# An edge pass over items of one destination block, with node products picked from SBUF

## The diff under test

- The edge pass goes over items: a tile of 128 edges together with one block of 128 destination nodes. A tile that spans two blocks stands in two items, and the edges that are foreign to an item's block go to a spare place. There are 1,616 item places, so 202 groups of 8.
- The source node's features alone are gathered (8 indirect DMAs a group, two tiles to a transposed block). The destination's half of W is multiplied once for all nodes (`node_products`, kept in SBUF: 128 x 49 x 256), and each tile picks its rows by a matmul with the one-hot of the destination within the block.
- W lies as 128 rows by 512 columns, so that one matmul of 512 columns makes the source product and the edge's part of the destination product; the one-hot matmul adds 256 columns to it.
- The edge features are loaded tile by tile at addresses from registers, once instead of twice; id rows come in 16 bits.
- out_i goes to a scratch tile instead of the row tile; VectorE works it in two halves, one for out_i and one for out_j.
- The item lists and `count_dst_blocks` move from `edge_softmax` ahead of the edge pass (`dst_items`), with the 50 counts over all edges replaced by one comparison of the tiles' first ids.

```diff
 def edge_pass(net, e):
-    GROUPS = T // (2 * G)
+    GROUPS = W // (2 * G)
...
-                sp.dma_start(in_i[q][D:2 * D, :], a["edge_t"][:, bass.ds(e0, GP)]).then_inc(ea_loaded[q], 16)
-                sp.dma_start(in_j[q][0:D, :], a["edge_t"][:, bass.ds(e0, GP)]).then_inc(ea_loaded[q], 16)
...
+                tiles = item_values(nc, sp, item[q][0:1, 0, :], T - 1)
...
+                for j in range(G):
+                    with Scratch(nc, sp):
+                        sp.dma_start(feats[q][D:2 * D, j * P:(j + 1) * P],
+                                     edge_tiles[:, bass.ds(tiles[j], 1), :].rearrange("d n e -> d (n e)")
+                                     ).then_inc(feats_loaded[q], 16)
...
                 for j in range(G):
                     pool.indirect_dma_start(
-                        out=gath[q][:, j, 0:D], out_offset=None, in_=net.h0_d,
-                        in_offset=bass.IndirectOffsetOnAxis(ap=idx_s[q][:, j:j + 1], axis=0)
-                    ).then_inc(gathered[q], 16)
-                    pool.indirect_dma_start(
-                        out=gath[q][:, j, D:2 * D], out_offset=None, in_=net.h0_d,
-                        in_offset=bass.IndirectOffsetOnAxis(ap=idx_d[q][:, j:j + 1], axis=0)
+                        out=gath[q][:, j * D:(j + 1) * D], out_offset=None, in_=net.h0_d,
+                        in_offset=bass.IndirectOffsetOnAxis(ap=idx[q][:, j:j + 1], axis=0)
                     ).then_inc(gathered[q], 16)
...
-            def out_of(q, j):
-                zj = z[j // 2 % 2][:, j % 2, :]
-                pe.matmul(zj[:, 0:OUTJ], in_i[q][:, j * P:(j + 1) * P], w_i[:, :], start=True, stop=True)
-                return pe.matmul(zj[:, OUTJ:2 * OUTJ], in_j[q][:, j * P:(j + 1) * P], w_j[:, :], start=True,
-                                 stop=True)
+            def outs(q, p, blocks):
+                pe.wait_ge(z_free, 1).then_inc(z_free, -1)
+                for t in TWO:
+                    j = 2 * p + t
+                    pe.matmul(z[p % 2][:, t, :], feats[q][:, j * P:(j + 1) * P], w[:, :], start=True, stop=False,
+                              skip_group_check=True)
+                    with Scratch(nc, pe):
+                        ins = pe.matmul(z[p % 2][:, t, OUTJ:WIDE], oh_dstT[q][:, j * P:(j + 1) * P],
+                                        products[:, bass.ds(blocks[j], OUTJ)], start=False, stop=True,
+                                        skip_group_check=True)
+                ins.then_inc(z_ready, 1)
...
+                    blocks = item_values(nc, pe, item[q][0:1, 1, :], (NBU - 1) * OUTJ)
...
+            def dst_hot(q):
+                v.wait_ge(ids_loaded[q], 48).then_inc(ids_loaded[q], -48)
+                v.tensor_scalar(oh_dstT[q][:, :], drow[q][:, :], net.part[:, 0:1], None,
+                                ALU.is_equal).then_inc(dst_onehot, 1)
...
-                        v.scalar_tensor_tensor(rk, z[k % 2][:, :, :], 0.0,
-                                               soft[k % 2][:, :].rearrange("p (t f) -> p t f", t=2),
-                                               ALU.max, ALU.add).then_inc(z_free, 1)
+                v.scalar_tensor_tensor(prod[:, :, 0:OUTJ], z[p % 2][:, :, 0:OUTJ], 0.0, soft[p % 2][:, :, 0:OUTJ],
+                                       ALU.max, ALU.add).then_inc(out_made, 1)
...
+                v.scalar_tensor_tensor(rows[q][:, tiles, 0:OUTJ], z[p % 2][:, :, OUTJ:WIDE], 0.0,
+                                       soft[p % 2][:, :, OUTJ:WIDE], ALU.max, ALU.add).then_inc(out_made, 1)
```

More of the change, by code:

```diff
@@ L26 @@
 WKS = -(-(WS + 2 * GS) // P)
+WL = WK * P
 TC = 112
 KC = T // TC
-TA = T + 2 * G
 NPAD = NB * P
@@ L279, in index_lists @@
         raw = [t.sb(f"raw{n}", [TC, KC, P], I32) for n in ("src", "dst")]
[L280 to L283, removed]
+        flt = t.sb("flt", [TC, KC, P])
+        src_u = t.sb("src_u", [P, T], U32)
+        digit = t.sb("digit", [P, T], I32)
+        lead = t.sb("lead", [TC, KC])
+        bound = t.sb("bound", [TC, NB])
+        below = t.sb("below", [TC, NB, KC])
+        count = t.sb("count", [TC, NB])
+        tiles = t.ps("tiles", [P, NB])
         tp = [t.ps(f"tp{q}", [P, 4, P]) for q in TWO]
-        loaded, low_stored = [net.sem(f"il_loaded{n}") for n in TWO], net.sem("il_low_stored")
-        low_made, rows_made = net.sem("il_low_made"), net.sem("il_rows_made")
+        loaded = [net.sem(f"il_loaded{n}") for n in TWO]
+        rows_made, counted, summed = net.sem("il_rows_made"), net.sem("il_counted"), net.sem("il_summed")
         turned, copied = net.sem("il_turned"), net.sem("il_copied")
-        chunks = [(n, k0, min(4, KC - k0)) for n in TWO for k0 in range(0, KC, 4)]
+        chunks = [(k0, min(4, KC - k0)) for k0 in range(0, KC, 4)]
         with nc.Block() as block:
@@ L308, in _ @@
                     for k in range(some):
-                        ins = pe.transpose(tp[i % 2][:, k, 0:TC], flt[n][:, k0 + k, :], net.ident[0:TC, 0:TC])
+                        ins = pe.transpose(tp[i % 2][:, k, 0:TC], flt[:, k0 + k, :], net.ident[0:TC, 0:TC])
                     ins.then_inc(turned, 1)
+                pe.wait_ge(counted, 1)
+                pe.matmul(tiles[:, :], net.ones[0:TC, :], count[:, :], start=True, stop=True).then_inc(summed, 1)
             @block.vector
@@ L321, in _ @@
-                for i, (n, k0, some) in enumerate(chunks):
-                    u = (net.src_u, net.dst_u)[n]
-                    v.wait_ge(turned, i + 1)
[L324 to L328, removed]
+                done(v.tensor_copy(lead[:, :], raw[1][:, :, 0]))
@@ new lines, in _ @@
+                done(v.tensor_scalar(bound[:, :], net.iota[0:TC, 0:NB], float(P), None, ALU.mult))
+                done(v.tensor_tensor(below[:, :, :], lead[:, None, :].to_broadcast([TC, NB, KC]),
+                                     bound[:, :].unsqueeze(2).to_broadcast([TC, NB, KC]), ALU.is_lt))
+                v.tensor_reduce(count[:, :], below[:, :, :], AX.X, ALU.add).then_inc(counted, 1)
+                for i, (k0, some) in enumerate(chunks):
+                    v.wait_ge(turned, i + 1)
+                    ins = v.tensor_copy(src_u[:, k0 * TC:(k0 + some) * TC].rearrange("p (k c) -> p k c", k=some),
+                                        tp[i % 2][:, 0:some, 0:TC]).then_inc(copied, 1)
@@ L344, in count_dst_blocks_vector @@
[L344 to L352, removed]
+                v.wait_ge(summed, 1)
@@ L355, in histogram_src @@
+                done(v.tensor_scalar(net.start_dst[:, :], tiles[:, :], float(P), -float(P // 2), ALU.mult, ALU.add))
+                done(v.tensor_scalar(net.start_dst[:, :], net.start_dst[:, :], 0.0, None, ALU.max))
 def histogram_src(net, m):
     nc = net.nc
-    net.start_src = m.sb("start_src", [P, NB])
-    net.first = m.sb("first", [P, NBU])
     GH = 16
@@ L516, in _, with node_products @@
             sp.wait_ge(rows_f.loaded, 48).then_inc(rows_f.loaded, -48)
+def node_products(net, e):
+    nc, a = net.nc, net.a
+    net.products = e.sb("products", [P, NBU, OUTJ])
+    with Mem(nc, "np") as t:
+        h = t.sb("h", [P, NBU, D])
+        wn = t.sb("wn", [D, OUTJ])
+        ht = t.sb("ht", [D, NBU * P])
+        tp = [t.ps(f"tp{q}", [D, 4, P]) for q in TWO]
+        ps = [t.ps(f"ps{q}", [P, 2, OUTJ]) for q in TWO]
+        loaded, turned, copied, done, taken = (net.sem("np_" + x) for x in ("loaded", "turned", "copied", "done", "taken"))
+        lots = [(b0, min(4, NBU - b0)) for b0 in range(0, NBU, 4)]
+        pairs = [(b0, min(2, NBU - b0)) for b0 in range(0, NBU, 2)]
+        with nc.Block() as block:
+            @block.sync
+            def _(sp):
+                sp.dma_start(h[:, :, :], node_view(net.h0_d[0:NU, :])).then_inc(loaded, 16)
+                sp.dma_start(wn[:, :], a["W"][0:D, :]).then_inc(loaded, 16)
+            @block.tensor
+            def _(pe):
+                pe.wait_ge(loaded, 32)
+                for i, (b0, some) in enumerate(lots):
+                    if i >= 2:
+                        pe.wait_ge(copied, i - 1)
+                    for k in range(some):
+                        ins = pe.transpose(tp[i % 2][:, k, :], h[:, b0 + k, :], net.ident[:, :])
+                    ins.then_inc(turned, 1)
+                pe.wait_ge(copied, len(lots))
+                for i, (b0, some) in enumerate(pairs):
+                    if i >= 2:
+                        pe.wait_ge(taken, i - 1)
+                    for k in range(some):
+                        ins = pe.matmul(ps[i % 2][:, k, :], ht[:, (b0 + k) * P:(b0 + k + 1) * P], wn[:, :], start=True,
+                                        stop=True)
+                    ins.then_inc(done, 1)
+            @block.scalar
+            def _(s):
+                for i, (b0, some) in enumerate(lots):
+                    s.wait_ge(turned, i + 1)
+                    s.copy(ht[:, b0 * P:(b0 + some) * P], tp[i % 2][:, 0:some, :].rearrange("d k e -> d (k e)")
+                           ).then_inc(copied, 1)
+            @block.vector
```

(160 more changed lines are left out.)

402 lines of the change are left out of this document (201 added, 201 removed).

## What the kernel has to compute

```python
i, j = (edge_index[0], edge_index[1])          # src, dst
x_i = x[i]
x_j = x[j]
out_i = act(jnp.concatenate([x_i, edge_attr], -1) @ W).reshape(-1, HEADS, DIM)   # act: softplus
out_j = act(jnp.concatenate([x_j, edge_attr], -1) @ W).reshape(-1, HEADS, DIM)   # W: 128 x 256
alpha = act((jnp.concatenate([out_i, out_j], -1) * att).sum(-1))
...
alpha = segment_softmax(alpha, i, N_NODES)
msg = out_j * alpha[:, :, None]
aggr = jax.ops.segment_sum(msg, i, num_segments=N_NODES)
out = aggr.mean(1) + bias
```

## Where the time went without the edit

| | |
|---|---|
| time, median of 3 | 19221.1 us (19207.5 to 19251.4) |
| the profiled execution: time, span | 19210.8 us, 19209.1 us |
| busy, share of the span | PE 37%, PE loads 28%, DVE 37%, ACT 23%, POOL 51% |
| granted TensorE clock, mean | 0.607 of full speed |
| DMA | 867780 packets, 1601.1 MB, mean 83 GB/s |

### One profiled run, no edit

The page is one execution under the profiler, slowest core; times in us unless marked ns, Lnnn a source line. Parts: engine busy times, 40 slices in busy tenths (PEclk is TensorE's granted clock), DMA queues, the critical chain, the costliest instruction groups (busy, mean ns, idle before and its releaser), DMA issues. The chain is left out here.

```text
span 19209.1 us, 142636 instructions
## 1 busy us (share of the span) xinstructions
PE 7199.3 (37%) x27704; PEld 5312.2 (28%) x27704; DVE 7150.3 (37%) x13868; ACT 4410.5 (23%) x7904; POOL 9853.7 (51%) x9676
## 2 busy tenths in 40 slices
PE   4434443433343443441000255095233242332357
PEld 3222222322222322221000155033222232222223
DVE  5444444444444544446411277102222222222221
ACT  0433343433333433331000266001000010000010
POOL 2555555555565555553777500603666646666600
PEclk8666666666666666665555566597555565555568
DMA  2333333333333333336011255083111121111136
GB/s 45 96 98 97 100 101 97 98 96 99 101 99 97 103 97 98 97 97 43 14 29 27 67 183 183 20 297 122 22 23 23 22 97 22 22 22 22 22 105 229
DMA packets 867780, 1601.13 MB, mean 83 GB/s; under 512 B 510501, under 2 KB 518669, under 8 KB 817280
## 3 DMA queue, kind: packets, MB, share of 16 engines
q1 hardware_dynamic: 435824, 1170.66, 19.1%
q0 software_dynamic: 331392, 426.19, 9.1%
q10 hardware_dynamic: 100368, 2.41, 0.6%
HBM read 1091.51 MB, written 505.30 MB: 83 GB/s over the span
## 5 line engine op out<-in xcount | busy, mean ns | idle before, releaser
L1378 POOL DMA_INDIRECT l2s_got<-rel_d,l2s_idx x3232 | 3259.3, 1008 | 2563.7 <-POOLq L1375 1600.6
L631 POOL DMA_INDIRECT rows_d<-edge_rows,edge_place x1576 | 1636.4, 1038 | 2641.0 <-POOLq L629 2171.6
L1404 PE MATMUL l2s_ps<-l2s_got,l2s_oh 128*128 128x65 f32 (+1 forms) x6464 | 1473.2, 421 | 3473.4 <-PEq L1402 2238.6
L766 DVE SCALAR_TENSOR_TENSOR edge_rows<-edge_z,edge_soft 128x1024 f32<-128x1024 f32 x784 | 956.1, 1220 | 4022.1 <-DVEq L764 2401.7
L1404 PEld LDWEIGHTS l2s_ps<-l2s_got,l2s_oh 128*128 128x128 f32 x6464 | 1409.0, 330 | 3538.9 <-issue 3538.9
L708 PE MATMUL edge_at<-edge_upto,edge_oh_loT 128*128 128x49 f32 x3136 | 757.2, 332 | 4041.7 <-issue 2430.3
L1097 POOL DMA_INDIRECT count_d<-all_list_val,all_list_idx x1568 | 1678.0, 1070 | 577.1 <-issue 467.5
L708 PEld LDWEIGHTS edge_at<-edge_upto,edge_oh_loT 128*128 128x128 f32 x3136 | 668.4, 252 | 4563.6 <-issue 4517.5
L623 POOL DMA_INDIRECT edge_gath<-h_d,edge_idx_d x1576 | 1611.8, 1023 | 480.5 <-issue 476.3
L619 POOL DMA_INDIRECT edge_gath<-h_d,edge_idx_s x1576 | 1593.1, 1011 | 500.9 <-issue 475.5
L1079 DVE TENSOR_TENSOR net_acc<-net_acc,l2s_ps 128x65 f32 (+1 forms) x3232 | 717.3, 222 | 3041.2 <-issue 2327.6
(11 more groups left out here) (342 smaller groups left out, 10194.6 us busy)
## 6 DMA issues: line engine op xcount, KB each, us to landing
at_rows<-rows_d SPq DMA_DIRECT2D x444, 528.0 KB
count_d<-edge_zero SPq DMA_DIRECT2D x196, 1024.0 KB
edge_srow<-in_src SPq DMA_DIRECT2D x197, 512.0 KB
edge_lrow<-lo_d SPq DMA_DIRECT2D x197, 512.0 KB
l1s_cnt<-count_d SPq DMA_DIRECT2D x49, 1600.0 KB, 6.7
l3s_cnt<-count_d SPq DMA_DIRECT2D x49, 1600.0 KB, 6.6
rel_d<-l2t_out SPq DMA_DIRECT2D x100, 768.0 KB, 3.3
l1s_cnt<-count_d SPq DMA_DIRECT2D x49, 1536.0 KB, 6.4
```

The source lines that it names most:

```text
L631: pool.indirect_dma_start(out=net.rows_d, out_offset=bass.IndirectOffsetOnAxis(ap=place[q][:, j:j + 1], axis=0), in_=rows[q][:, j, OUTJ:OU ...
L1378: pool.indirect_dma_start(out=got[r][:, j, 0:cols], out_offset=None, in_=table, in_offset=bass.IndirectOffsetOnAxis(ap=idx[i][:, k:k + 1], ...
L1404: ins = pe.matmul(ps[q][:, j, 0:wide], oh[q][:, j, :], got[r][:, j, 0:wide], start=True, stop=True)
```

## Expected

No engine was full; dependences bound the edge pass: 42.7 us a group, less 10.5, plus 2, gives 34; 202 groups take 6,870 us, 1,490 less. Counting saves about 100, node products cost 50: 17,700 us, range 16,300 to 19,000.

## Measured

Faster: a run takes 0.8% less time than it did.

The kernel after takes 19,073.9 us (19,031.6 to 19,106.1) against 19,219.1 us for the kernel before: a ratio of 0.992, 95% interval 0.991 to 0.994. It is faster by 0.8%; the prediction said 8% and a range up to 19,000. Beside the experiments, where the kernel before takes 18,696 us, the same two kernels stand at 0.996 (0.994 to 0.998).

What follows compares the result with a forecast made beforehand.

Steps and rivals of the forecast that it cites:

- 10.5 us leave the chain: Edge pass: removing 8 of 24 indirect DMAs takes 10.5 us of GpSimd a group (31.5 to 21.0) out of the chain.
- 2 us of longer matmuls enter it: Edge pass: longer TensorE matmuls add 2 us a group to the chain, so a group takes 34 us.
- the 7 us that were feared: Edge pass, TensorE: with 512 one-hot columns instead of 256, z matmuls go from 14.0 to about 21 us a group.
- about 1 us of VectorE: Edge pass: the added destination one-hot was priced at about 1 us of VectorE.
- The other side that was named: Edge pass: standstills grow with loop instructions and register loads; 46 us a group, kernel 20,100 us; slower given 0.11.
- the standstills: Edge pass: TensorE and ScalarE idle together 10.8 and 12.2 us at a time, mostly in a loop body's second group.
- 100 us of saved counting against 50 us of node products: Outside the edge pass: cheaper counting of blocks saves about 100 us, node products cost about 50 us.

## Afterwards

### Why the prediction was wrong

The prediction was 17,700 us, 8% less; the kernel after takes 19,074 us, 0.8% less. The direction was right, the size was not.

- **Main cause.** The halved gathers paid in full, and the new kernel's own work took nearly all of it back, more than half of it by the place of one operation. On the chips of the experiments, leaving the destination's gathers out of the old kernel, and nothing else (out_i then lacks the node's share), took it from 18,685 to 16,372 us: 2,313 less. The whole change brings some 70 us there. In the new kernel, moving the one-hot of the destination ahead of the third pair of tiles of the group, and nothing else, took it from 18,620 to 17,334 us: 1,286 of the 2,313 us were lost by its place. VectorE makes this one-hot behind the third pair, the histogram pick and the ranks, and TensorE stands 8.0 us a group until it is there. In the traces the third pair's products then come under GpSimd's gathers, where ScalarE's wait for them is 7 to 8 us; with the one-hot early it is 1.0 us in one group of a loop body and 5.8 in the other.
- **"10.5 us leave the chain": right.** Alone it was 11.8 us a group in the old kernel, although GpSimd waited there for finished rows for a quarter of the time. An engine that waits can still be in the chain, here through what others wait for while it works.
- **"2 us of longer matmuls enter it": this step failed.** From the old kernel with half the gathers to the new one a group went from 29.1 to 38.9 us: 9.8 us entered, not 2. The matmuls were the smaller part. They grew from 14.0 to 16.7 us a group, by less than the 7 us that were feared, with a granted clock of 0.70 instead of 0.62. But the prediction priced the added one-hot by its duration, "about 1 us of VectorE" (0.75 us measured), and not by its place in VectorE's order, which cost 6.4 us a group.
- **With the one-hot early the kernel would have come near the forecast.** 17,334 of 18,685 us is a ratio of 0.928; the predicted 17,700 of 19,221 is 0.921. Part of that is luck: the gathers brought more than was said (11.8 for 10.5 us) and what came in more too (3.3 for 2).
- **The other side that was named** had the standstills not be GpSimd's doing but grow with the loop's instructions and register loads. They go with GpSimd's gathers. In the new kernel with plain loads of the same bytes in place of the gathers the time is 17,057 us, 1,563 less, with the register loads of TensorE and SyncE still in the loop. In the trace of the old kernel, for which the prediction left the cause open, ScalarE's 34 waits for z outside GpSimd's issuing ended within 0.21 us of the last matmul's modelled end, and 57 of 78 that ran into gathers more than 1 us behind it, up to 23.9 us.
- **Outside the pass.** The prediction had 100 us of saved counting against 50 us of node products. Measured, 144.7 us are added ahead of the first product, where the item lists now stand, and 53.9 us go behind the last: 91 us more instead of 50 less.
- **What stays open.** The new kernel with the early one-hot (17,334 us) is still 962 us above the old one with half the gathers (16,372 us). Six more groups are some 180 us of it (6 at 29 to 32 us) and some 100 us lie outside the pass. The rest, from 29.1 to 32.4 us a group, was not taken apart; longer products and the one-hot's work are in it. Four more gathers in the new kernel cost 487 us where a pure chain would have cost 1,010. Why TensorE's signals are late while GpSimd issues is open too.

### What to carry to other kernels

Price a new operation by the last thing that waits for it and by what stands ahead of it in its engine's order: 0.75 us of VectorE behind 7.2 us of unrelated work cost 6.4 us in every group, though VectorE had stood idle for 14 us just before that work, and moving one line got it back. When no engine of a loop is near full, find the ring that closes the period and see which part of the work meets which transfer; a delay can cost more than its length when it moves other work into a bad stretch. Measure an experiment's base along with it: the kernel before took 19,219 us in the first runs and 18,678 to 18,696 us on the three chips of the experiments, 2.8% less, more than the change was worth.

### What the runs showed of the hardware

- While GpSimd issues indirect gathers, one every 1.25 us, TensorE's signals come late. In the kernel after all 49 waits of ScalarE for the third pair's product ended more than 1 us behind the last matmul's modelled end, 10.0 us on average, and all 49 for the first pair, outside GpSimd's work, within 0.13 us. 47 of the 49 late ones ran into gathers, two into the scatter alone. VectorE took up ScalarE's results of the same pairs 0.3 us after they were made.
- It is TensorE's signal that comes late, not ScalarE that takes it late: the semaphore events have it 0.11 us ahead of ScalarE's start in all 49 late cases. In 17 of the 49 groups the signals of two pairs came within 0.14 us of each other, with at least 2.6 us of matmuls between them by the records, so there the signals were held and not the work. For the other groups this was not shown. The Trainium skill, "Perfetto Trace Analysis", section "Summary: the profiler window per engine type", has TensorE's end as estimated, so the ends used here are a model; the trace agrees in so far as the 49 waits outside GpSimd's work ended within 0.13 us of them.
- Indirect scatters did the same in places. With one plain load from SyncE's queue in place of the gathers, 34 of 39 waits for z that ran into scatter issue ended more than 1 us late; with the destination one-hot made early as well 4 of 73; in the kernel before 3 of the 69 that ran into the scatter alone. What makes the difference was not looked into.
- The Trainium skill, "SBUF — State Buffer", section "Who interferes with whom", says that a DMA never contends with a compute engine. No run here tests it for the bytes moved: plain loads of the same 256 KB took the kernel to 17,057 us, but in 59 of 63 groups none of their packets started between the modelled end of the third pair's matmuls and ScalarE's start. It does not speak of late signals as they are seen with GpSimd's gathers, where the measurement decides.
- In the kernel before, the two groups of one loop body were unlike: of 85.7 us on average the first took 33 and the second 53, with ScalarE's long waits mostly in the second. With the destination's gathers left out they took 29 and 30, in the kernel after 40 and 41.
